# Graph layer with two residual norms: large SBUF tiles allocated first, small ones last

## The edit

Only the order of allocation changes. Tiles of 16 to 32 bytes per partition (count, Be, Dn, degree, inv_count, inv_degree) stood ahead of x_hi and all that follows it: 9 tiles, 144 bytes per partition by their declared sizes. Further small tiles (stats, moments, varp and so on) stood ahead of ident, the weights and the bias rows. After the change all of them, with mask_col and the W2 sums, come last, and ident_bf (256 bytes) comes behind ones. No instruction, type, shape, semaphore or order of work is touched. The tiles ahead of x_hi, from adj_raw to HT, are allocated as before.

```diff
         HT_bf = sb("HT_bf", [P, NB, NB, P], BF16)
         HT = [sb(f"HT{q}", [P, NB, N], F32R) for q in range(2)]
-        count = [sb(f"count{q}", [P, NB]) for q in range(2)]
-        Be = [sb(f"Be{q}", [P, NB]) for q in range(2)]
-        Dn = [sb(f"Dn{q}", [P, NB]) for q in range(2)]
-        degree, inv_count, inv_degree = sb("degree", [P, NB]), sb("inv_count", [P, NB]), sb("inv_degree", [P, NB])
 
 
         x_hi, x_lo = sb("x_hi", [P, NB, D], F32R), sb("x_lo", [P, NB, D], F32R)
...
         w_row = sb("w_row", [1, N])
 
+
+        W1T_hi, W1T_lo = sb("W1T_hi", [P, DB, HID], F32R), sb("W1T_lo", [P, DB, HID], F32R)
+        W2T_hi, W2T_lo = sb("W2T_hi", [P, HB, D], F32R), sb("W2T_lo", [P, HB, D], F32R)
+        MT_hi, MT_lo = sb("MT_hi", [P, DB, D], F32R), sb("MT_lo", [P, DB, D], F32R)
+        Wv_hi, Wv_lo = sb("Wv_hi", [P, DB, D], F32R), sb("Wv_lo", [P, DB, D], F32R)
+        b1_row, b2_row = sb("b1_row", [P, HID]), sb("b2_row", [P, D])
+        w2beta = sb("w2beta", [P, D])
+        ident, ones, ident_bf = sb("ident", [P, P]), sb("ones", [P, P]), sb("ident_bf", [P, P], BF16)
+
+
+        mask_col = sb("mask_col", [P, B, NB])
+        W2_parts = sb("W2_parts", [P, DB, 16])
+        W2_sum, W2_mean, w2beta_col = sb("W2_sum", [P, DB]), sb("W2_mean", [P, DB]), sb("w2beta_col", [P, DB])
+        count = [sb(f"count{q}", [P, NB]) for q in range(2)]
+        Be = [sb(f"Be{q}", [P, NB]) for q in range(2)]
+        Dn = [sb(f"Dn{q}", [P, NB]) for q in range(2)]
+        degree, inv_count, inv_degree = sb("degree", [P, NB]), sb("inv_count", [P, NB]), sb("inv_degree", [P, NB])
         stats = [sb(f"stats{n}", [P, 4, 6]) for n in range(3)]
...
         exp_sum, exp_inv = sb("exp_sum", [1, 1]), sb("exp_inv", [1, 1])
-
-
-        ident, ident_bf, ones = sb("ident", [P, P]), sb("ident_bf", [P, P], BF16), sb("ones", [P, P])
-        mask_col = sb("mask_col", [P, B, NB])
-        b1_row, b2_row = sb("b1_row", [P, HID]), sb("b2_row", [P, D])
-        W1T_hi, W1T_lo = sb("W1T_hi", [P, DB, HID], F32R), sb("W1T_lo", [P, DB, HID], F32R)
-        W2T_hi, W2T_lo = sb("W2T_hi", [P, HB, D], F32R), sb("W2T_lo", [P, HB, D], F32R)
-        MT_hi, MT_lo = sb("MT_hi", [P, DB, D], F32R), sb("MT_lo", [P, DB, D], F32R)
-        Wv_hi, Wv_lo = sb("Wv_hi", [P, DB, D], F32R), sb("Wv_lo", [P, DB, D], F32R)
-        w2beta = sb("w2beta", [P, D])
-        W2_parts = sb("W2_parts", [P, DB, 16])
-        W2_sum, W2_mean, w2beta_col = sb("W2_sum", [P, DB]), sb("W2_mean", [P, DB]), sb("w2beta_col", [P, DB])
```

## The program it belongs to

```python
def hypergraph_conv(x, adj, W, b):
    H = (adj != 0).astype(x.dtype)
    w = adj.reshape(N, -1)[:, :C]
    xw = jnp.einsum('ncd,hd->nch', x, W)
    Dn = jnp.einsum('nce,ne->nc', H, w); Dn = jnp.where(Dn > 0, 1.0 / Dn, 0.0)
    Be = H.sum(axis=1);                  Be = jnp.where(Be > 0, 1.0 / Be, 0.0)
    m = Be[:, :, None] * jnp.einsum('nce,nch->neh', H, xw)
    return Dn[:, :, None] * jnp.einsum('nce,neh->nch', H, m) + b
...
    h = jax.nn.relu(hypergraph_conv(x, adj, W1, b1))       # 256 -> 512 features
    h = layer_norm(h, gamma, beta)
    x = _layernorm(x + hypergraph_conv(h, adj, W2, b2) + x)
...
    q, k = jnp.split(x @ Wqk, 2, axis=-1)
    v = x @ Wv
    agg = jnp.einsum('bij,bjd->bid', adj, k * mask[:, :, None])
    w = inv_scale * mask * jnp.einsum('bid,bid->bi', q, agg)
    x = _layernorm(x + jax.nn.softmax(w, axis=1)[:, :, None] * v)
```

## The kernel as it stood

| | |
|---|---|
| time, median of 3 runs | 688.63 us (688.51 to 688.98) |
| profiled execution: its time | 688.68 us |
| profiled execution: its span | 686.7 us |
| granted TensorE clock, mean | 0.991 |
| TensorE matmul busy | 661.0 us, 96% of the span |
| VectorE busy | 582.0 us, 85% |
| ScalarE busy | 350.5 us, 51% |
| GpSimd busy | 205.9 us, 30% |
| DMA queue q1 | 52.66 MB, 28.5% of 16 engines |

### One profiled run, no edit

One profiled execution on the slowest core, in us unless ns is written; L12 is line 12 of the kernel. 1 busy time (PEld: TensorE's weight loads), 2 busy tenths in 40 slices (PEclk: granted clock), 3 DMA queues, 4 the chain that ended last, 5 costly groups with the idle time before them and its releaser, 6 DMA issues.

```text
span 686.7 us, 11895 instructions
## 1 busy us (share of the span) xinstructions
PE 661.0 (96%) x4382; PEld 597.3 (87%) x4382; DVE 582.0 (85%) x1561; ACT 350.5 (51%) x683; POOL 205.9 (30%) x183
## 2 busy tenths in 40 slices
PE   8989999999999999999999999999999999999992
PEld 7778998989899898988989898898989889898871
DVE  5978889888898888889898888989888988888586
ACT  5554546455554744555474454547455464645321
POOL 0234133242513324241332424133242323323201
PEclk9999999999999999999999999999999999999997
DMA  8743331232333124232321423232142313100001
GB/s 292 140 114 49 106 78 47 86 99 64 77 107 79 47 62 113 74 77 85 79 68 62 109 78 77 65 101 68 63 100 86 76 48 103 37 1 32 1 1 61
DMA packets 75770, 53.43 MB, mean 78 GB/s; under 512 B 45248, under 2 KB 62528, under 8 KB 75712
## 3 DMA queue, kind: packets, MB, share of 16 engines
q1 hardware_dynamic: 75712, 52.66, 28.5%
HBM read 36.34 MB, written 8.39 MB: 65 GB/s over the span
## 4 chain that ended last, share of the span: by engine, by line
PE 86%; DVE 4%; ACT 2%; POOL 1%; issue 1%; POOLq 0%; ACTq 0%
PE bank L315 17%; PE bank L421 12%; PE bank L432 12%; PE bank L359 11%; PE bank L343 9%; PE bank L334 8%; PE bank L404 6%; PE bank L393 6%; PE bank L376 4%; PE bank L369 2%; POOL gy L1252 1%; DVE stats L843 1%; DVE x1T_lo L887 0%; DVE wide L892 0%; ACT HT L593 0%
## 5 line engine op out<-in xcount | busy, mean ns | idle before, releaser
L432 PE MATMUL bank<-W2T_hi,wide 128*128 128x256 f32 x512 | 93.4, 281 | 0.0
L616 ACT ACTIVATE r<-z 128x512 f32<-128x512 f32 x64 | 40.4, 631 | 100.0 <-DVE z L839 99.7
L1233 POOL TENSOR_TENSOR varp<-moments,eps_col 128x4 f32<-128x4 f32 x48 | 10.1, 210 | 270.2 <-DVE moments L852 270.2
L359 PE MATMUL bank<-W1T_hi,gy 128*128 128x512 f32 x256 | 83.3, 396 | 1.5 <-ACT gy L626 1.5
L432 PEld LDWEIGHTS bank<-W2T_hi,wide 128*128 128x128 f32 x512 | 79.8, 190 | 0.9 <-issue 0.2
L827 DVE SCALAR_TENSOR_TENSOR wide<-bank,Be,wide 128x256 fp32r<-128x256 f32 x128 | 54.0, 475 | 26.2 <-ACT wide L608 26.2
L608 ACT ACTIVATE wide<-bank,Be 128x256 fp32r<-128x256 f32 x128 | 53.8, 471 | 43.0 <-PE bank L315 41.2
L1252 POOL TENSOR_TENSOR gy<-y,gy 128x512 fp32r<-128x512 f32 x32 | 42.0, 1315 | 106.9 <-ACT gy L652 106.9
L432 PE MATMUL bank<-W2T_lo,wide 128*128 128x256 f32 x256 | 71.9, 281 | 0.0
L315 PE MATMUL bank<-gy,H 128*128 128x256 f32 x512 | 64.0, 284 | 3.0 <-POOL gy L1252 3.0
L315 PEld LDWEIGHTS bank<-gy,H 128*128 128x128 f32 x512 | 62.4, 192 | 3.4 <-issue 3.4
(11 more groups left out here) (139 smaller groups left out, 1610.4 us busy)
## 6 DMA issues: line engine op xcount, KB each, us to landing
adj_raw<-in_adj_dram SPq DMA_DIRECT2D x15, 1024.0 KB, 5.6
x_raw<-in_x_dram SPq DMA_DIRECT2D x16, 512.0 KB, 3.9
out_dram<-result SPq DMA_DIRECT2D x15, 512.0 KB, 3.2
row<-in_adj_dram SPq DMA_DIRECT2D x16, 256.0 KB, 4.2
maskrow<-in_nodemask_dram SPq DMA_DIRECT2D x16, 256.0 KB, 3.3
adj_raw<-in_adj_dram SPq DMA_DIRECT2D x4, 256.0 KB, 4.4
y<-in_L_gnn_W_dram SPq DMA_DIRECT2D x1, 512.0 KB, 8.5
v<-in_L_gnn_W_dram SPq DMA_DIRECT2D x1, 512.0 KB, 11.1
```

The source lines that it names most:

```text
L359: last = pe.matmul(bank[z_bank[c]][:, :], g[:, d, cols(c)], w[:, d, :], start=(d == 0 and g is gy_hi and w is W1T_hi), stop=(d == DB - 1 a ...
L432: last = pe.matmul(bank[y1_banks(b)[c // 2]][:, cols(c % 2, D)], s[:, k, cols(c)], w[:, k, :], start=(k == 0 and s is rT_hi and w is W2T_h ...
```

## On the chip

The edit cost 0.76% of the run time.

The changed kernel takes 693.84 us (median of 6 runs, 693.49 to 694.11), the kernel before, timed beside it, 688.81 us. The ratio is 1.0076 with a 95% interval from 1.0063 to 1.0089: the change makes the kernel slower by 0.76%, about 5.0 us. The profiled execution took 693.49 us, with a span of 691.5 us and a mean granted TensorE clock of 0.990 (before 686.7 us and 0.991).

A forecast was written before the change was run, and what follows sets the result against it. The prediction took TensorE to bound the kernel, with 86% of the chain that ended last. No instruction changes and no displacement price was seen, so its terms summed to a 0.0 us change: 688.6 us, range 687.4 to 690.0 us.

The forecast's parts named there:

- TensorE bounds the kernel: TensorE holds 86% of the chain that ended last; a layout helps only through the pace of matmuls or their waits.
- No row shows a price of displacement: Matmuls, weight loads and VectorE work were said to last alike with aligned or displaced tiles, such as 188 ns per load.
- the price of nothing: Moving the tiles' addresses was taken to add 0.0 us to TensorE's matmuls, as nothing on the path is shortened.
- The sum of 0.0 us: Whole kernel: a change of 0.0 us, leaving 688.6 us; within 0.2% was given a chance of 0.80.
- VectorE pays no price for displaced tiles: VectorE's 128x512 work: 679 ns with aligned maskrow as SBUF input, 680 ns with displaced tiles at input and output.
- The way to slower: Aligned operand pairs meeting in memory cost each of 4382 matmuls 1 ns: 4.4 us later, 693.0 us; slower by over 0.2%: 0.11.
- Nothing in the rows points to it: Claim that no profile row before the change hints at a 1 ns cost for matmuls with both operands aligned.
- the upper end of 690.0 us: Top of the predicted range for the whole kernel's time, 687.4 to 690.0 us.

## Review

### Why the prediction of no change was wrong

The measured 0.76% more comes from the pace of TensorE's matmuls, set by the address offset between the tile that a matmul streams and the tile that it loads as weights. Where that offset is a multiple of 256 bytes, matmuls of 256 columns start every 120 ns and those of 512 columns every 227 to 229 ns; at the offsets of the kernel before most of them start every 117 and 233 ns. Before, H and HT lay at 0 modulo 512 bytes, x_hi to w_row at 288 and the weight matrices at 224, so nearly all pairs had another offset; the change set every offset to a multiple of 512 bytes. Runs that only put unused tiles between the others show it. With the old offsets put back and the small tiles left last, the kernel took 688.65 us (before 688.62 beside it). With every large tile off the 512-byte grid by the same 288 bytes, so that the offsets stayed, it took 693.79 us, and with all tiles behind HT moved by 256 bytes 693.57. With H and HT alone moved by 288 bytes it took 691.96 us: gather_edges and make_y2, which read them, went from 120 to 118 ns and make_g from 228.7 to 233.3, and no other stage of TensorE's large products moved by more than 0.8 ns. (Stages have the names of their functions in the kernel.)

- **That TensorE bounds the kernel, so that only the pace of matmuls or of what they wait for counts: right.** TensorE is busy for 5.2 us more, VectorE for 0.5 us more, and the span is 4.8 us longer.
- **"No row shows a price of displacement": this step failed, and with it the price of nothing that the sum put on TensorE's matmuls.** It compared a displaced moving tile with aligned weights, the reverse, and both displaced, and found equal times: 512 matmuls of 256 columns in 62.4 us, 256 of 512 columns in 62.4 us. But each of these pairs had its two tiles at a nonzero offset from one another (288, -288 and, with both displaced, -64 bytes). The comparison asked of each tile whether it is on the grid, and the pace depends on the pair. Equal busy times of differing pairs showed only that they were all of one kind.
- **The trace before held one pair of the other kind, and it was not used.** make_S streams kT against x1T, both displaced by the same 288 bytes. It starts a 512-column matmul every 228.2 ns, against 233.2 in make_g and 233.4 in make_z. It was already at offset 0, so it hardly moved (227.5 after). Two of its three rows before (busy us, mean ns; the first row holds the slow start of the stage) show 391 and 389 ns, against the 396 of make_g and make_z:

```profile
L421 PE MATMUL bank<-kT_hi,x1T_hi 128*128 128x512 f32 x128 | 40.8, 400 | 2.4 <-issue 1.6 <-DVE kT_lo L902 0.3
L421 PE MATMUL bank<-kT_lo,x1T_hi 128*128 128x512 f32 x128 | 39.7, 391 | 0.0
L421 PE MATMUL bank<-kT_hi,x1T_lo 128*128 128x512 f32 x128 | 39.4, 389 | 0.0
```

These rows alone would not have settled it, since make_kT, whose two tiles lay 64 bytes apart, shows 391 and 392 ns as well and kept its pace (229.7 ns before, 229.8 after).
- **The sum of 0.0 us was therefore wrong; in the mean a pass of the loop is 0.29 us longer.** gather_edges costs 0.20 (64 matmuls), make_y2 0.10 (32), make_y1 0.10 (48), and make_g gives back 0.08 (16); the other stages together give back 0.02. Over the 14 passes that is 4.1 us, and the first and last graphs add 0.7.
- **Two terms that look large in the pace do not count in the end.** make_z gets faster by 384 times 5.5 ns, 2.1 us, but its gain becomes a wait: the transposes behind it need VectorE's z, which is not ready sooner. With only make_z's pair brought to offset 0, it started every 227.1 instead of 233.4 ns, TensorE's waits for z came to 2.4 us, against 0.2 in the run with all the old offsets, and the kernel took 687.93 us, a ratio of 0.9995 (0.9984 to 1.0005). make_v loses 4.5 ns on each of 384 matmuls, but there was slack behind it: from the start of make_kT to the start of make_S it is 5.68 us before (228.56 to 234.24) and 5.68 after (230.09 to 235.77).
- **That VectorE pays no price for displaced tiles: right.** Its rows of 679 and 680 ns, one with an aligned input and one displaced, became 680 and 681.
- **The way to slower that it named was near the one that came.** It said that no matmul had both operands aligned and that such pairs might meet in the memory, for 1 ns each and 693.0 us, and gave slower a chance of 0.11. It is 2 to 5 ns on 256 columns and a gain of 5 ns on 512 in make_g and make_z. That 693.0 us lies near the measured 693.84 is luck of the price, a uniform 1 ns standing for losses and gains of several. Common alignment is not even needed: offset 0 off the grid does the same. "Nothing in the rows points to it" made its chance small, but a pair of a kind that the kernel before hardly has can't be excluded by rows of the other kind; the upper end of 690.0 us left no room for it.

The Trainium skill, page "SBUF — State Buffer", section "Who interferes with whom", counts two SBUF read ports for TensorE, one for the moving operand and one for LDWEIGHTS, calls them independent, and says that TensorE waits on no other engine. These runs don't show the two reads as independent of each other's addresses: with the same instructions, the distance between the two tiles changed the pace of gather_edges from 116.8 to 120.0 ns, and the measurement decides. No run here tests the second part.

The page "TensorE: Matmul & The Clock Gate", section "Back-to-back issue gap", gives N/2.4 + 2.5 ns for isolated warm matmuls; worked out from it as an estimate, that is 109 ns for 256 columns and 216 for 512. In these traces, with a weight load to each matmul and a granted clock of 0.99 (the level of 2.4 GHz), it is 117 to 120 and 228 to 233 ns, so by that estimate 8 to 17 ns a matmul lie on top, and the placement moves 2 to 6 ns of them.

What stays open is the mechanism. Only offsets were varied, not an address against another engine's access, and no run shows why 256 columns lose where 512 gain. With H and HT moved so that their offset was -288 bytes in place of +288, gather_edges started every 118.3 instead of 116.8 ns, so the nonzero offsets are not all alike either. Taken modulo 256 the two are 224 and 32, and a run with 32 bytes gave 116.7 ns; this fits a period of 256 bytes, which was tested directly only for 0 and 256. The offset is not the whole of the pace either: at the same -64 bytes make_v started every 115.2 ns in the kernel before and every 116.1 in the run that brought only make_z's pair to 0.

### What to carry to other kernels

Where TensorE bounds a kernel with a weight load to each matmul, the relative placement of the weights' tile and the moving tile is worth about 3% of the pace of 256-column float32r matmuls, and putting everything on a round grid gave these the slower placement; those of 512 columns gained about 2% by it. To judge a layout change, sort the matmuls by the offset of their pair, modulo 256 bytes, and read the time from start to start of each kind; a row where both tiles are "displaced" may be a pair at offset 0. Then count a faster stage only if what follows it doesn't wait for another engine.

### What the runs showed that was not expected

- Offsets between weights and moving tile of 0 and 256 bytes: 256-column matmuls every 119.7 to 120.0 ns. 32 and 64 bytes: 116.7 to 117.6 ns. +288: 116.8 ns; -288: 118.3.
- 512-column matmuls go the other way: 227 to 229 ns at 0 and 256 bytes, 232.4 at 128, 233.2 to 233.4 at +288, -288 and -64. The exception is make_kT, with 12 matmuls a pass: 229 to 231 ns at 0, 64 and 256 alike.
- Weight loads ahead of make_y2's 256-column matmuls lasted 188 ns at an offset of +288 and 192 ns at 0; ahead of the 512-column ones of make_g and make_z they lasted 188 ns before and after.
- Moving all tiles by 288 bytes together changed nothing that can be measured (693.79 against 693.84 us).
